# Edge blocks of a graph kernel dealt out anew over its three stages

## The edit

The first pass takes 3 and 2 blocks by turns (63 in all), the second 9 (225), the cell 5 and 4 by turns (103). The message buffers of a run of groups are named by a list of places for each pair of groups: with an odd number in a pair, the last blocks of the pair use place 1 again. In the first pass a third block stands ahead of the fourth projection; in the cell a fifth one ahead of the input product. The cell's 24 slots are all written out, where 20 were in a loop. The first fill of the sums on GpSimd is 14 memsets instead of one, and the cell's preparation of late blocks on VectorE stands further back.

```diff
-SA, SB = 12, 4
-QA, QB = 2, 10
+QA, QB, QC = (3, 2), (9, 9), (5, 4)
+SA, SB = sum(QA) + sum(QB), 1
...
+class Blocks:
+    def __init__(self, beside, groups, column, earlier=()):
+        self.beside, self.earlier, self.pair = beside, list(earlier), sum(beside)
+        self.column = column
+        whole = self.pair - self.pair % RING
+        self.places = [k % RING for k in range(whole)] + [1 + k for k in range(self.pair - whole)]
...
+            back = next(b for b in range(1, of.pair + 1) if of.places[(k - b) % of.pair] == self.place)
+            self.free = self.n - (back - 1)
...
+IN_A = Blocks(QA, GROUPS, 0)
+IN_B = Blocks(QB, GROUPS, sum(QA), IN_A.used)
+IN_C = Blocks(QC, GROUPS - 1, 0)
+EARLY = [n - SC for n in QC]
...
-                pool.memset(keep["red"][:, 0:RT, :], 0.0)
+                for t in range(0, RT, 7):
+                    pool.memset(keep["red"][:, t:min(RT, t + 7), :], 0.0)
...
                     pool.wait_ge(edge_in[c.u], 16 * (c.i + 1))
-                    wait(pool, super_done, c.n - (RING - 1))
+                    wait(pool, super_done, c.free)
...
-                    project(3)
-                    segment(super_a(i, u, 1), alone=not more)
+                    if QA[u] == 3:
+                        segment(IN_A.at(i, u, 1))
+                    project(3, after=QA[u] == 3)
+                    segment(IN_A.at(i, u, QA[u] - 1), alone=not more)
                     accumulate(2, after=True)
...
                     if more:
                         attend(g + 1, after=more)
+                    feed(g, 4, more)
                     edges(4)
-                    feed(g, 4, more, after=more)
-                    feed(g, 5, more)
+                    feed(g, 5, more, after=more)
+                    feed(g, 6, more)
+                    if more:
+                        turn_attention(g + 1)
                     edges(5)
...
 def each_slot(eng, slot):
-    slot(0, 0, 0)
-    slot(1, 1, 0)
-    with eng.Fori(1, PAIRS - 1) as i:
-        slot(i * 2, 0, i)
-        slot(i * 2 + 1, 1, i)
-    slot(GROUPS - 3, 0, PAIRS - 1)
-    slot(GROUPS - 2, 1, PAIRS - 1)
+    for g in range(GROUPS - 1):
+        slot(g, g % 2, g // 2)
...
                     reset_gate(g, u, 0)
-                    input_new(g, u, 0)
+                    if e and present(g, 0):
+                        segment(IN_C.at(i, u, 0))
+                    input_new(g, u, 0, after=e and present(g, 0))
                     update_gate(g, u, 0)
...
-                first_late()
                 load_reach(0)
...
                 dve.wait_ge(c_in, 96)
+                first_late()
```

More of the change, by code:

```diff
@@ L75, with start, at @@
 assert VALID <= (TPG - 1) * P and TPG == 4
-TAIL = FILLED - GROUPS * SA
 assert RT + 1 < TILES and P + TILES <= RW
-assert SA == QA + QB and GROUPS * SA < FILLED <= GROUPS * SA + (GROUPS - 2) * SB
-assert GROUPS % 2 == 1 and EP >= E and TILES <= P
-assert 2 * QA % RING == 0 and 2 * QB % RING == 0 and SB == RING and TAIL <= P
+assert GROUPS % 2 == 1 and TILES <= P
+class Blocks:
[4 more added lines that the diff above has]
+        self.places = [k % RING for k in range(whole)] + [1 + k for k in range(self.pair - whole)]
+        self.total = groups // 2 * self.pair + (beside[0] if groups % 2 else 0)
+        self.used = self.earlier + [self.places[k % self.pair] for k in range(self.total)]
+    def start(self, i, u):
+        return i * self.pair + (u * self.beside[0] + len(self.earlier))
+    def at(self, i, u, q):
+        return Block(self, i, u, q)
@@ new lines, with __init__ @@
+class Block:
+    def __init__(self, of, i, u, q):
+        k = u * of.beside[0] + q
+        self.i, self.u, self.q = i, u, q
+        self.n = i * of.pair + (k + len(of.earlier))
+        self.s = i * SA + (of.column + k)
+        self.following = self.s + (1 if k < of.pair - 1 else 1 + SA - of.pair)
+        self.place = of.places[k]
+        self.turn = i * of.places.count(self.place) + (of.places[:k].count(self.place)
+                                                       + of.earlier.count(self.place))
+        if isinstance(i, int):
+            before = [m for m in range(self.n) if of.used[m] == self.place]
+            self.free = before[-1] + 1 if before else 0
+        else:
+            back = next(b for b in range(1, of.pair + 1) if of.places[(k - b) % of.pair] == self.place)
+            self.free = self.n - (back - 1)
@@ new lines, with taken_by @@
+IN_A = Blocks(QA, GROUPS, 0)
+IN_B = Blocks(QB, GROUPS, sum(QA), IN_A.used)
+IN_C = Blocks(QC, GROUPS - 1, 0)
+EARLY = [n - SC for n in QC]
+SKIPPED = range(PAIRS * SA + QA[0], PAIRS * SA + sum(QA))
+CLOSING = range(SKIPPED.stop + QB[0], FILLED)
+TAIL_BLOCKS = [*SKIPPED, *CLOSING]
+TAIL = len(TAIL_BLOCKS)
+assert QB[0] == QB[1] == 9 and set(QA) <= {2, 3} and set(QC) <= {4, 5} and EP >= E
+assert 0 < TAIL <= IN_C.total and TAIL <= P and FILLED + 1 < SUPER
+def taken_by(g):
+    return min(TAIL, IN_C.start(g // 2, g % 2) + EARLY[g % 2])
@@ L84, in wait, with pieces, loads @@
+def pieces(g):
+    out, start = [], IN_C.start(g // 2, g % 2)
+    for q, s in enumerate(TAIL_BLOCKS[start:start + QC[g % 2]]):
+        if out and out[-1][1] * SA + out[-1][2] + out[-1][3] == s and s % SA:
+            out[-1][3] += 1
+        else:
+            out.append([q, s // SA, s % SA, 1])
+    return out
+def loads(g):
+    return sum(len(pieces(n)) for n in range(g % 2, g + 1, 2))
 def wait(eng, sem, value):
@@ L249, in norm_phase @@
         ve, tt = m.sb("var_eps", [P, BATCH], F32), m.sb("newton", [P, BATCH], F32)
-        dst = m.sb("dst", [P, SUPER, SC], I32)
-        ends = m.sb("ends", [P, 2, SUPER], F32)
-        ends_all = m.sb("ends_all", [P, 2, SUPER], F32)
+        dst = m.sb("dst", [P, FILLED + 1, SC], I32)
+        ends = m.sb("ends", [P, 2, FILLED + 1], F32)
+        ends_all = m.sb("ends_all", [P, 2, FILLED + 1], F32)
         x_in = [m.sem(f"x_in{u}") for u in range(2)]
@@ L349, in _ @@
                 dve.wait_ge(ends_done, 4)
-                dve.tensor_copy(keep["tail_reach"][:, :, :], keep["reach"][:, GROUPS * SA:GROUPS * SA + TAIL + 1, :]
-                                ).then_inc(ends_done, 1)
+                dve.tensor_copy(keep["tail_reach"][:, 0:len(SKIPPED), :],
+                                keep["reach"][:, SKIPPED.start:SKIPPED.stop, :])
+                dve.tensor_copy(keep["tail_reach"][:, len(SKIPPED):TAIL + 1, :],
+                                keep["reach"][:, CLOSING.start:FILLED + 1, :]).then_inc(ends_done, 1)
                 dve.wait_ge(ends_done, 5)
@@ L426, in mix_phase @@
         rec = m.sb("rec", [P, TPG * KT, HPT], F32)
-        edge_a = [m.sb(f"edge_a{u}", [P, QA, 3, SC], I32) for u in range(2)]
-        edge_b = [m.sb(f"edge_b{u}", [P, QB, 3, SC], I32) for u in range(2)]
+        edge_a = [m.sb(f"edge_a{u}", [P, max(QA), 3, SC], I32) for u in range(2)]
+        edge_b = [m.sb(f"edge_b{u}", [P, max(QB), 3, SC], I32) for u in range(2)]
         msg = [m.sb(f"msg{r}", [P, SC, MW], F16) for r in range(RING)]
@@ L497, in _, with edges_a, edges_b @@
             def _(sp):
[L498 to L502, removed]
+                def edges_a(i, u):
+                    at = IN_A.column + u * QA[0]
+                    sp.dma_start(edge_a[u][:, 0:QA[u], :, :], a["edges_a"][i][:, at:at + QA[u], :, :]
+                                 ).then_inc(edge_a_in[u], 16)
+                def edges_b(i, u):
+                    at = IN_B.column + u * QB[0]
+                    sp.dma_start(edge_b[u][:, 0:QB[u], :, :], a["edges_a"][i][:, at:at + QB[u], :, :]
+                                 ).then_inc(edge_b_in[u], 16)
                 def load_x(g, u):
@@ L523, in group_a @@
                     if more:
-                        wait(sp, super_done, QA * g)
-                        edges_a(g + 1, 1 - u)
+                        wait(sp, super_done, IN_A.start(i, u))
+                        edges_a(i + u, 1 - u)
                 each_group(sp, group_a)
@@ L570, in gather @@
                         pool.indirect_dma_start(
-                            msg[c.ring][:, k, 0:2 * D], None, d["pairs"],
+                            msg[c.place][:, k, 0:2 * D], None, d["pairs"],
                             bass.IndirectOffsetOnAxis(edge[c.u][:, c.q, 0, k:k + 1], 0)
-                        ).then_inc(gathered[c.ring], 16)
+                        ).then_inc(gathered[c.place], 16)
                 def group_a(g, u, i, more):
-                    for q in range(QA):
-                        gather(super_a(i, u, q), edge_a, edge_a_in)
+                    for q in range(QA[u]):
+                        gather(IN_A.at(i, u, q), edge_a, edge_a_in)
                 def group_b(g, u, i, more):
-                    for q in range(QB):
-                        gather(super_b(i, u, q), edge_b, edge_b_in)
+                    for q in range(QB[u]):
+                        gather(IN_B.at(i, u, q), edge_b, edge_b_in)
                 each_group(pool, group_a)
```

(125 more changed lines are left out.)

42 lines of the change are left out of this document (15 added, 27 removed).

## What the kernel has to compute

```python
xn = _layernorm(x)
# graph part: sum of messages over the edges of a node, then a GRU cell
msg = xn[src] + relvectors[edge_type]
red = segment_sum(msg, dst)
gnn = _gru_cell(red, xn)
# mix part: linear attention (sums of phi(k) v over all nodes), then a feed-forward block
k_phi, q_phi = _phi(xn @ Wk + bk), _phi(xn @ Wq + bq)
kv, k_sum = einsum(k_phi, v), k_phi.sum()
out = (q_phi @ kv) / (q_phi @ k_sum + 1e-6) @ Wo + bo
x1 = _layernorm(xn + out); mix = _layernorm(x1 + relu(x1 @ W1 + b1) @ W2 + b2)
x = x + gnn + mix
# eight experts, each of three matrices, weighted by a softmax over the mean of the features
x = x + experts(_layernorm(x))
```

## Baseline

| what | before |
|---|---|
| median of 3 runs | 4326.17 us (4316.71 to 4327.31) |
| profiled execution | 4313.2 us, span 4311.4 us |
| TensorE matmuls busy | 3957.0 us, 92% |
| VectorE busy | 2693.4 us, 62% |
| ScalarE busy | 1962.8 us, 46% |
| GpSimd busy | 1630.2 us, 38% |
| moved by DMA | 406.49 MB, mean 94 GB/s |

### One profiled run, no edit

One profiled execution on the slowest core, in us unless ns is written; L12 is line 12 of the kernel. 1 busy time (PEld: TensorE's weight loads), 2 busy tenths in 40 slices (PEclk: granted clock), 3 DMA queues, 4 the chain that ended last, 5 costly groups with the idle time before them and its releaser, 6 DMA issues. The chain is left out here.

```text
span 4311.4 us, 74998 instructions
## 1 busy us (share of the span) xinstructions
PE 3957.0 (92%) x21542; PEld 3106.8 (72%) x21543; DVE 2693.4 (62%) x6436; ACT 1962.8 (46%) x3120; POOL 1630.2 (38%) x1572
## 2 busy tenths in 40 slices
PE   0699889999999999879999969999999999999999
PEld 0355566666666666658787858888888888888888
DVE  8555555556666666567777756666666656565655
ACT  5444222222222222233233346666666666666666
POOL 2466577777777777656665400000000000000000
PEclk9999899999999999989999979999999999999999
DMA  7666444444444444345555420000000000000000
GB/s 240 206 215 198 124 130 129 128 128 129 129 128 131 126 131 130 108 147 161 166 161 157 133 84 30 20 10 19 10 19 10 19 10 19 10 19 10 19 10 17
DMA packets 249640, 406.49 MB, mean 94 GB/s; under 512 B 42456, under 2 KB 185120, under 8 KB 249504
## 3 DMA queue, kind: packets, MB, share of 16 engines
q0 software_dynamic: 75072, 205.10, 16.2%
q1 hardware_dynamic: 171584, 195.78, 14.0%
q10 hardware_dynamic: 2848, 4.19, 0.3%
HBM read 326.03 MB, written 78.91 MB: 94 GB/s over the span
## 5 line engine op out<-in xcount | busy, mean ns | idle before, releaser
L570 POOL DMA_INDIRECT mix_msg<-xn_pairs,mix_edge_b x1000 | 1030.1, 1030 | 335.1 <-issue 320.5
L2124 DVE TENSOR_TENSOR moe_act_lo<-moe_act,moe_act_hi 128x512 fp32r<-128x512 f32 (+1 forms) x800 | 540.1, 683 | 511.7 <-ACT moe_act_hi L1992 509.3
L1992 ACT ACTIVATE moe_act<-moe_ps_h,moe_shift,moe_scale 128x512 f32<-128x512 f32 (+1 forms) x800 | 618.1, 773 | 393.2 <-PE moe_ps_h L1843 352.9
L1992 ACT ACTIVATE moe_act_hi<-moe_ps_h,moe_shift,moe_scale 128x512 fp32r<-128x512 f32 (+1 forms) x800 | 611.4, 764 | 0.0
L1275 POOL DMA_INDIRECT gru_msg<-xn_pairs,gru_edge x364 | 370.2, 1017 | 251.7 <-issue 121.4
L1843 PE MATMUL moe_ps_y<-moe_w_hi,moe_act_hi 128*128 128x256 f32 x1568 | 440.7, 281 | 6.3 <-DVE moe_x L2130 3.5
L1843 PE MATMUL moe_ps_y<-moe_w_lo,moe_act_hi 128*128 128x256 f32 x1568 | 437.8, 279 | 0.0
L1843 PE MATMUL moe_ps_y<-moe_w_hi,moe_act_lo 128*128 128x256 f32 x1568 | 437.3, 279 | 0.0
L604 PE MATMUL mix_ps_seg<-mix_msg,mix_hot 128*128 128x272 f16 x1428 | 344.2, 282 | 99.0 <-DVE mix_hot L955 50.8
L2137 DVE SCALAR_TENSOR_TENSOR moe_x<-moe_ps_y,moe_gate,moe_x 128x256 f32<-128x256 f32 x784 | 325.5, 478 | 127.2 <-PE moe_ps_y L1843 127.2
L758 PE MATMUL mix_ps_pc<-mix_w,mix_h 128*128 128x256 f32 x1600 | 359.8, 381 | 0.5 <-issue 0.3
(11 more groups left out here) (245 smaller groups left out, 7786.2 us busy)
## 6 DMA issues: line engine op xcount, KB each, us to landing
mix_msg<-xn_pairs,mix_edge_b POOLq DMA_INDIRECT x1000
xn_turned<-mix_xT SPq DMA_DIRECT2D x26, 512.0 KB, 3.8
mix_xT<-xn_turned SPq DMA_DIRECT2D x26, 512.0 KB
mix_xn<-xn_rows SPq DMA_DIRECT2D x25, 512.0 KB, 4.3
gru_xT<-xn_turned SPq DMA_DIRECT2D x25, 512.0 KB, 3.5
gru_raw<-in_x SPq DMA_DIRECT2D x25, 512.0 KB, 4.6
gru_raw<-mid_rows SPq DMA_DIRECT2D x25, 512.0 KB, 5.6
all_rows<-gru_raw SPq DMA_DIRECT2D x25, 512.0 KB, 3.2
```

The costliest lines, as they stand in the source:

```text
L570: pool.indirect_dma_start(msg[c.ring][:, k, 0:2 * D], None, d["pairs"], bass.IndirectOffsetOnAxis(edge[c.u][:, c.q, 0, k:k + 1], 0)).then_ ...
L1992: ins = act.activation(t[:, b, 0:tiles * P], p_h[l][b][:, 0:tiles * P], ACT.Relu, scale=scale[:, l, c:c + 1], bias=shift[:, l, c:c + 1])
L2124: dve.tensor_tensor(act_lo[l][e % 2][:, b, 0:tiles * P], act_f[l][:, b, 0:tiles * P], act_hi[l][e % 2][:, b, 0:tiles * P].bitcast(F32), AL ...
```

## Measured

The kernel now needs 1.5% less time.

The kernel after takes 4257.51 us (median of 4 runs, 4252.35 to 4259.2), beside 4325.52 us before (4 runs): a ratio of 0.9847, 95% interval 0.9832 to 0.9861.

The account below looks back on a forecast made before the run. GpSimd's gathers were taken to bound the second pass, with TensorE close behind, and TensorE the first pass and cell. Terms of -100 + 38 + 38 = -24 us led to 4,300 us, range 4,262 to 4,332 us.

Parts of the forecast that it names:

- the main reason: Second pass: GpSimd's gathers, issued one after another, set the pace; 36 instead of 40 a group shorten it.
- 100 us for the second pass: Second pass: each of 25 groups goes from 53.0 to 49.0 us, 4.0 us less, 100 us gained.
- The two limits that the forecast worked out: Second pass, a group after the change: GpSimd needs 47.7 us with 36 gathers, TensorE 48.6 us with its waits.
- The two prices: Losses from added blocks: first pass 13 blocks, 34 us plus some 4 us; cell 12 blocks at 3.1 us, 38 us.
- 4 us for the shared message buffer: First pass: some 4 us lost because the fifth block of each pair shares a message buffer with the second.
- What was taken as nothing: The fill in 14 pieces, the unrolled slots and the moved preparation were forecast to cost or gain nothing.
- The strongest way to the other side: TensorE's waits hold second pass at 51 us a group, 50 gained; first pass loses 50, cell 40: 4,366 us; no separate chance.

## Looking back

### Why the prediction missed

**The main cause: fewer gathers on the engine that paced the second pass.** The forecast was 4,300 us, with a range down to 4,262; measured were 4257.51 us. The direction and the main reason were right. In the second pass before, GpSimd issued 40 gathers a group one after another: 40 times 1.030 us and a gap of 0.305 us are 53.4 us, the whole period of 53.39 us. With 36 gathers the period is 48.48 us, 4.92 us shorter, near four undisturbed gathers of 1.25 us. It is shown both ways. With only the four gathers left out of the kernel before, and all of TensorE's work kept, the second pass fell from 1300.1 to 1237.3 us. With four idle gathers added to the kernel after it rose from 1179.5 to 1295.4 us. With three quarters of TensorE's matmuls left out for two blocks of each group, and all 40 gathers kept, 30 us less of busy time, it stayed at 1302.2 us.

The gathers are not all of it. Left out alone they gave 62.8 of the 120.6 us, and then TensorE held a group at 50.84 us. The other 57.8 us came because the change lowered TensorE's limit too: with still fewer gathers on the kernel after a group took 48.20 us. Of these 2.64 us a group, 1.0 us is matmul time and 1.6 us idle time, as the waits for VectorE's one-hot tile went from 45.9 to 2.1 us in 24 groups; whether the block less or the new order of work on TensorE and VectorE ended them is not shown.

**The step that failed: 100 us for the second pass; it gave 120.6 us.** A group was forecast to go from 53.0 to 49.0 us and went from 53.39 to 48.48 us. The start, from 302 gathers in one stretch of 400 us, was 0.4 us low. The end was 0.5 us high: the forecast had worked out limits of 47.7 us for GpSimd and 48.6 us for TensorE and took 49.0 us because they were so close, but the measured period is that of GpSimd's gathers, 48.3 us of 48.48, with almost nothing on top. In 24 periods that makes 118.0 us instead of 96; the last group gave 2.6 us instead of 4.0.

**The two limits that the forecast worked out were wrong inside.** TensorE's 48.6 us is near the truth because two errors cancel. For TensorE the forecast had 46.9 us of work and 1.7 us of waits for the one-hot tile. With 32 gathers on the kernel after, where TensorE is the limit, they are 47.8 us busy and 0.4 us idle, 48.20 us in all. The work was too low because a block was priced at 2.65 us, the sum of its matmuls' durations. They overlap. The eight matmuls of one visit in the kernel before:

```profile
1053.67 0.29 PE L604 MATMUL mix_ps_seg<-mix_msg,mix_hot 128*128 128x272 f16 x1
1053.79 0.27 PE L606 MATMUL mix_ps_seg<-mix_msg,mix_hot 128*128 128x256 f16 x1
...
1054.47 0.27 PE L606 MATMUL mix_ps_seg<-mix_msg,mix_hot 128*128 128x256 f16 x1
```

From the first start to the last end they take 1.07 us and not 8 x 0.28, so 1.19 visits are about 1.3 us. For GpSimd the forecast scaled a mean of 1.32 us to 36 gathers, 47.7 us. That mean holds undisturbed gathers of 0.95 us with a gap of 0.305 us, and stretched ones. The stretches come with VectorE's work (shown in the last section) and were 3.2 us a group with 40 gathers as with 36, so 36 x 1.255 + 3.2 = 48.4 us is the better sum. That they stay is read from these two traces alone: in the kernel before with 36 gathers, at a mean of 1.058 us, they come to 3.9 us.

**The two prices were 5 us too high each, and that near by luck.** For the first pass 38 us were forecast and 33.0 measured, for the cell 38 and 32.8. The forecast made nearly all of this TensorE work, 2.65 and 3.1 us a block. In fact TensorE's busy time rose by 13.8 us in the first pass and by 19.0 us in the cell, 1.1 and 1.6 us a block; the rest, 19.2 and 13.8 us, is idle time. In the first pass its waits for the one-hot tile rose from 5.0 to 18.3 us, and 7.6 us of waits for gathers are new, where the forecast put 4 us for the shared message buffer; they come about 28 us apart, once in a pair of groups, or a multiple of that, which fits the shared buffer but is not shown by a run without it. In the cell the waits for gathers are 16.3 us, and there were none before. A price of work twice too high stood for waits that were put at almost nothing.

**What was taken as nothing.** The start ended 4.9 us earlier, which is told below. The way from the last feed-back matmul to the cell's first gate matmul went from 34.3 to 33.3 us, so the moved preparation shows no cost there. Whether the 24 slots written out cost anything inside the cell is not shown.

The errors add up: -20.6 in the second pass, -5.0 and -5.2 for the two prices, -4.9 at the start, -1.2 in the rest, 36.9 us of the 60.9 - 24 = 36.9 us by which the profiled executions differ from the sum. The strongest way to the other side, TensorE's waits holding the second pass at 51 us a group, did not come; with ten blocks they would have held it at 50.84 us, with nine blocks and the new order the floor is 48.20.

### What to carry to other kernels

An engine of 76% busy time can be the one that sets a stage: look at whether its gaps all have the same length and no releaser, and whether instruction and gap, times their number, make up the stage's period (here 40 x 1.335 = 53.4 us). To price taking some of them away, ask which part of their mean is another engine's doing and stays. Measure the period between the same event of the first and of the last group; a stretch that ends at the last event of the last group holds the length of that work as well (18.8 us here, 0.8 us a group if it is divided by 24). Take what a run of matmuls costs from the first start to the last end, not from the sum of durations that overlap. Dealing work out between stages pays until the paced engine meets the next one: here four gathers off a group brought the period to 48.48 us and TensorE's floor was 48.20, so the next four were worth 6.5 us in all.

### What the runs showed of the hardware

**A gather stretches when it starts beside VectorE's work on two SBUF operands.** In the kernel after a gather that started 0.14 us after a tensor-tensor of 1.23 us with both inputs in SBUF took 1.91 us instead of 0.95. The Trainium skill, in "SBUF — State Buffer", section "Who interferes with whom", says that a VectorE instruction with two SBUF inputs contends with a GpSimd instruction that reads SBUF; this trace agrees, by the 1.91 us, for an indirect gather. Over the second pass of that trace, 302 gathers started while VectorE stood idle and 72 while it added a product from PSUM to the sums: none of them took longer than 1 us. Of 23 that started while it multiplied two SBUF tiles of 128x1024, 22 did, with a mean of 1.44 us.

**A fill on GpSimd can hold VectorE, and cutting it up helps only at times.** VectorE's first small scalar operation (128x8, 0.17 us when it runs alone) in the kernel before, with one fill of 22.31 us on GpSimd:

```profile
14.62 8.45 DVE L309 TENSOR_SCALAR norm_var_eps<-norm_mean_var 128x8 f32<-128x8 f32 x1
```

The same operation in the kernel after, with 14 fills of 1.69 us:

```profile
14.27 1.15 DVE L387 TENSOR_SCALAR norm_var_eps<-norm_mean_var 128x8 f32<-128x8 f32 x1
```

And in the kernel after with 40 gathers, where the 14 fills are the same:

```profile
14.97 8.67 DVE L387 TENSOR_SCALAR norm_var_eps<-norm_mean_var 128x8 f32<-128x8 f32 x1
```

In the first it ends as the fill ends (at 23.07 us, the fill at 23.05), and a wait of that length fits the Trainium skill, "SBUF — State Buffer", section "Who interferes with whom": an operation of VectorE in its two-port mode and one of GpSimd exclude each other for a whole instruction. No run here shows in which mode VectorE's operation ran. With 14 pieces it got in between two of them in the kernel after and, at 0.98 us, in the one with 32 gathers; in the one with 40 it was held through five of them to their end. The first value product came at 146.0 and 145.2 us in the first two and at 150.8 us in the third, beside 150.9 us before: the 4.9 us at the start go with this wait, and the pieces give no warrant for them. What decides it is open.

**An edit in one stage moved another.** In the kernel with TensorE's blocks thinned the experts, whose program and shapes are those of the kernel before, took 17.0 us longer (1780.5 beside 1763.5 us from their first layer's first matmul to the end). Their waits there, 2,700 to 4,200 us, have two lines that the kernel before has not:

```profile
PEld moe_ps_h L1843 <- issue: 17.8, 10, 1.8
PE moe_ps_h L1843 <- issue: 15.8, 10, 1.6
```

Ten times TensorE stood about 1.6 us for nothing that the profile shows, at a granted clock of 1.00. The cause was not tried.
